# A graph and attention block: small tables kept on chip, two orders changed, and the second layer's initial rows stored in pass 1

## The chip, the core and the metric

The kernel runs on one core of a Trainium2 chip. The metric is the device time of one execution in microseconds; three executions of the kernel before gave 3562.02, 3562.14 and 3564.8 us, median 3562.14 us. All rows below come from one profiled execution that took 3564.51 us, with a span of 3562.8 us from its first to its last instruction.

## The reference, cut to what matters

```python
xn = layernorm(x)                                     # x: 50000 rows of 256, f32
def conv(t, W, b):                                    # 25000 edges, plus one loop per node
    deg  = segment_sum(ew, dst) + 1;  dinv = rsqrt(deg)
    norm = dinv[src] * ew * dinv[dst]                 # loops: dinv**2
    return segment_sum((t @ W)[src] * norm, dst) + b
t1  = 0.9 * conv(xn, W1, b1) + 0.1 * xn
gnn = 0.9 * conv(t1, W2, b2) + 0.1 * t1
q, k, v = split(xn @ Wqkv);  k = softmax(k, over the 50000 rows)
ctx = k.T @ v per head                                # 8 heads of 32
gate = sigmoid(gelu((xn*ln_g + ln_b) @ Wg1 + bg1) @ Wg2 + bg2)
mix  = (q @ ctx * gate) @ Wproj + bproj
x = x + gnn + mix
out = x + sign(sgn(y) @ sgn(w).T) * (|y| @ |w|.T) + bias,  y = layernorm(x)
```

(The reference writes the layer norm inside the gate and the last step with logarithms; the products are what the kernel computes.)

## The kernel before, in words

The 50000 rows go through the core in 98 tiles of 512 rows (128 partitions with 4 rows each). The last tile starts at row 49488, so that 44 of its partitions repeat rows of the tile before it. The edges, sorted by destination, lie as 128 partitions of 196; one pair of columns (256 edges) is handled with each tile. There is a setup and four passes over the tiles, each with its own block of instructions for every engine, and each closed before the next starts:

- **Setup** (names `i_`): the degree of every node by products of one-hot matrices (lines 348 to 361, TensorE line 459), its inverse root `dinv`, the weights in two parts each, and the tables `info_d` (for each edge its source, destination and weight), `drow_d` and `dinv_d` in DRAM.
- **Pass 1** (`g_`, lines 498 to 747): reads x, normalises it (`xn`, ScalarE), transposes it (TensorE), multiplies it with two matrices side by side (`pPQ`, 24 products of 512 columns and 4 of 256 for a tile) and stores `q_d` (the rows that the first layer's messages gather) and `h1_d` (the initial rows of that layer's sums). It also stores the scales and shifts of the layer norm (`st_d`), a factor for the gate (`r2_d`) and each edge's coefficient (`c1_d`).
- **Pass 2** (`k_`, lines 750 to 1081), the softmax pass: normalises x again, makes the keys, the running maximum, the exponentials and their sums; gathers messages from `q_d` and adds them into `h1_d` by indirect DMAs of GpSimd. On the side, `base` (line 863) makes `xb` = x + 0.01 xn on VectorE, and SP stores it as the initial rows of the second layer's sums, `agg2_d`.
- **Pass 3** (`m_`, lines 1084 to 1421): the gate and the projection, and the second layer's messages, gathered from `h1_d` and added into `agg2_d`.
- **Pass 4** (`f_`, lines 1424 to 1622): sums, the second layer norm and the last product. The change doesn't touch it.

The order on each engine is written by hand: each engine has a function `step(a)` for tile t, in which `a.ahead(k)` is tile t + k, and an engine does its instructions strictly in that order. `after(engine, semaphore, n)` lets an engine wait until a semaphore has reached n. A DMA adds 16 to its semaphore when it has landed. Buffers are rings: `a.u` is the tile's place in a ring of four, `a.b` in a ring of two, and `a.uses()` is how often the tile's place in a ring of two was used before.

The orders in pass 1, in step t: VectorE does `statistics(t+3)`, `rest(t+1)` (the lower part of the transposed tile), `first_step(t, 0..2)`, `shifts(t+3)`, `first_step(t, 3)`. The four `first_step`s (line 662) make the four parts of `h1` of tile t, each after ScalarE's `scaled` (line 734) has made the same part of `qs`, which waits for TensorE. SP does `load_x(t+4)`, `load_small(t+3)`, `store_roots(t+1)`, `store(t-1)`. `qs` and `h1` are rings of two:

```python
def load_small(a):                                                       # SP, line 526
    after(sp, h_r, ROWS * (a.t - 3))
    sp.dma_start(dv[a.u][:, :], tile_rows(dinv_d, a.t)).then_inc(small_in[a.u], 16)
    after(sp, c1_r, a.t - 3)
    sp.dma_start(info[a.u][:, :], of_pair(info_d, a.t)).then_inc(small_in[a.u], 16)
def first_step(a, r):                                                    # VectorE, line 656
    if r == 0:
        after(dve, rows_out[a.b], 32 * a.uses())
```

In pass 3 TensorE does, in step t: the gate's first product `pH`, the product `pO`, `edge_sums`, the gate's second product `pGt` (after VectorE's `rest_of_hidden`, line 1258), and both halves of `projection(t-1)`. VectorE does `coefs(t+1)`, `join(t-2, 1)`, `scale_hidden(t)` (line 1253, whose factor `hscale` it reads with a stride of four elements), `alike(t+1)`, `rest_of_hidden(t)`, `rest_of_messages(t+1)`, `gated(t)`, `join(t-1, 0)`, `rest_of_gated(t)`.

Of the kernel before, what the change touches and what calls it, by code (L numbers as in the profile page):

```python
# [9 lines left out]
KEEP = 0.1  # L10
# [4 lines left out]
P, ROWS = 128, 4  # L15
# [84 lines left out]
def build_gps(nc, x, src, dst, edge_weight, W1, b1, W2, b2, Wqkv, Wproj, bproj, ln_g, ln_b,  # L100
# [7 lines left out]
    with ExitStack() as ctx:  # L108
# [34 lines left out]
        st_d = dram("st_d", (TILES, P, 12))  # L143
# [18 lines left out]
        gsum, esum = sb("gsum", [P, 2, D]), sb("esum", [P, 2])  # L162

# [53 lines left out]
        with ExitStack() as s0:  # L217
# [30 lines left out]
            info_r, dstT_p, dstT_r, kept = sem("info_r"), sem("dstT_p"), sem("dstT_r"), sem("kept")  # L248
# [5 lines left out]
            def _(sp):  # L254
# [24 lines left out]
                sp.wait_ge(info_r, 1)  # L279
                sp.dma_start(info_d.rearrange("p t f -> p (t f)"), info[:, :, :].rearrange("p t f -> p (t f)")).then_inc(kept, 16)  # L280
# [4 lines left out]
                sp.dma_start(dinv_d.rearrange("(p c) a -> p (c a)", c=LO), dinv[:, :]).then_inc(kept, 16)  # L285
                sp.wait_ge(kept, 16 * 6)

            @block.gpsimd
            def _(pool):
# [4 lines left out]
                pool.iota(iota_lo[:, :], [[1, LO]], base=0, channel_multiplier=0, allow_small_or_imprecise_dtypes=True).then_inc(setup_pool, 1)  # L294
# [30 lines left out]
            def _(dve):  # L325
# [3 lines left out]
                ch = Chain(dve, dve_steps, 19, 0)  # L329
# [3 lines left out]
                ch.link(v.tensor_scalar(hi_i[:, :], dstf[:, :], 1.0 / LO, -0.5, ALU.mult, ALU.add))  # L333
                ch.now()
                ch.link(v.tensor_copy(hi[:, :], hi_i[:, :]))
                ch.now()
                ch.link(v.scalar_tensor_tensor(lo[:, :], hi[:, :], -float(LO), dstf[:, :], ALU.mult, ALU.add))
                ch.now()
                v.tensor_scalar(fix[:, :], lo[:, :], float(LO) - 0.5, None, ALU.is_gt)
                ch.link(v.tensor_scalar(hi_i[:, :], lo[:, :], -0.5, None, ALU.is_lt))  # L340
                ch.now()
                ch.link(v.tensor_tensor(fix[:, :], fix[:, :], hi_i[:, :], ALU.subtract))
                ch.now()
                ch.link(v.tensor_tensor(hi[:, :], hi[:, :], fix[:, :], ALU.add))
                ch.link(v.scalar_tensor_tensor(lo[:, :], fix[:, :], -float(LO), lo[:, :], ALU.mult, ALU.add))
                ch.now()
# [19 lines left out]
                dve.wait_ge(src_in, 32)  # L366
                v.tensor_copy(info[:, :, 0:2].bitcast(i32), by_pair(src_i))
                v.tensor_copy(info[:, :, 2:4].bitcast(i32), by_pair(dst_i))
                v.tensor_copy(info[:, :, 4:6], by_pair(dstf))
                v.tensor_copy(info[:, :, 6:8], by_pair(ew_all)).then_inc(info_r, 1)  # L370

                dve.wait_ge(deg_sum, 1)
                ch.link(v.tensor_scalar(deg[:, :], pB[:, 0:LO], 1.0, None, ALU.add))
# [5 lines left out]
                ch.link(v.reciprocal(dinv[:, :], droot[:, :]))  # L379
                ch.now()  # L380
                ch.link(v.tensor_tensor(dsq[:, :], dinv[:, :], dinv[:, :], ALU.mult))
                ch.link(v.tensor_tensor(dinv[:, :], dinv[:, :], dpos[:, :], ALU.mult))
# [5 lines left out]
                v.tensor_tensor(dinv[:, :], dinv[:, :], dsq[:, :], ALU.mult).then_inc(dinv_ready, 1)  # L388
# [20 lines left out]

                dve.wait_ge(setup_pe, 1)  # L410
# [40 lines left out]
            def _(pe):  # L451
# [3 lines left out]
                t.matmul(pB[:, 0:LO], zeros[:, 0:P], zeros[:, 0:LO], start=True, stop=False)  # L455

                def add_chunk(i, u):
                    pe.wait_ge(hot_ready, i * UN + u + 1)
                    t.matmul(pB[:, 0:LO], oneh[u][:, :], onel[u][:, :], start=False, stop=False).then_inc(hot_used, 1)
# [4 lines left out]
                t.matmul(pB[:, 0:LO], zeros[:, 0:P], zeros[:, 0:LO], start=False, stop=True).then_inc(deg_sum, 1)  # L464
# [33 lines left out]
        with ExitStack() as s1:  # L498
# [5 lines left out]
            r2 = ring1("r2", 4, [P, ROWS])  # L504
            xTh, xTl = ring1("xTh", 2, [P, 2, TILE], f32r), ring1("xTl", 2, [P, 2, TILE], f32r)
            qs, h1 = ring1("qs", 2, [P, ROWS, D]), ring1("h1", 2, [P, ROWS, HW])
            info, dvd, c1 = ring1("info", 4, [P, INFO]), ring1("dvd", 4, [P, 2]), sb1("c1", [P, TILES, 2])
            pT, pPQ = ps1("pT", [P, 2, TILE]), ps1("pPQ", [P, ROWS, 2 * D])

            x_in, small_in = sems("x_in", 4), sems("small_in", 4)  # L510
            rows_out, st_out, c1_out = sems("rows_out", 2), sems("st_out", 4), sem("c1_out")
            stat_steps, stat_r, root_r, nmr_steps, norm_r, xn_r = (
                sem("stat_steps"), sem("stat_r"), sem("root_r"), sem("nmr_steps"), sem("norm_r"), sem("xn_r"))
            xT_p, hi_r, lo_r, pq_p, q_r, h_r, hcol_r = (
                sem("xT_p"), sem("hi_r"), sem("lo_r"), sem("pq_p"), sem("q_r"), sem("h_r"), sem("hcol_r"))
            dvd_in, c1_r, zeroed = sem("dvd_in"), sem("c1_r"), sem("zeroed")
# [3 lines left out]
            def _(sp):  # L520
                def load_x(a):
                    if a.live():
                        after(sp, xn_r, a.t - 3)
                        sp.dma_start(flat(xt[a.u]), tile_rows(x, a.t)).then_inc(x_in[a.u], 16)

                def load_small(a):
                    if a.live():
                        after(sp, h_r, ROWS * (a.t - 3))
                        sp.sem_inc(carried_sp, 1)
                        sp.dma_start(dv[a.u][:, :], tile_rows(dinv_d, a.t)).then_inc(small_in[a.u], 16)  # L530
                        after(sp, c1_r, a.t - 3)
                        sp.dma_start(info[a.u][:, :], of_pair(info_d, a.t)).then_inc(small_in[a.u], 16)

                def store_roots(a):
                    if a.live():
                        sp.wait_ge(norm_r, a.t + 1)
                        sp.dma_start(of_tile(st_d, a.t), roots[a.u][:, :]).then_inc(st_out[a.u], 16)
                        row = r2_d[a.t:a.t + 1, :] if a.fixed() else r2_d[bass.ds(a.t, 1), :]
                        sp.dma_start(row.rearrange("a (p r) -> (a p) r", r=ROWS), r2[a.u][:, :]).then_inc(st_out[a.u], 16)

                def store(a):
                    if not a.live():
                        return
                    if a.fixed() and a.t == TILES - 1:

                        sp.wait_ge(rows_out[1 - a.b], 32 * (TILES // 2))
# [13 lines left out]
                for u in range(3):  # L560
                    load_small(At(0, u))
                store_roots(At(0, 0))
                walk(sp, step)
                store(At(24, 1))
                sp.wait_ge(c1_r, TILES)
                sp.dma_start(c1_d.rearrange("p t c -> p (t c)"), c1[:, :, :].rearrange("p t c -> p (t c)")).then_inc(c1_out, 16)
                for b in range(2):
                    sp.wait_ge(rows_out[b], 32 * (TILES // 2))
                for u in range(4):
                    n = len(range(u, TILES, 4))  # L570
                    sp.wait_ge(st_out[u], 32 * n)
                sp.wait_ge(c1_out, 16)

            @block.gpsimd
            def _(pool):
                def tile_roots(a):
# [4 lines left out]
                    after(pool, st_out[a.u], 32 * a.i)  # L581
                    pool_waits_done(pool)
                    pool.tensor_tensor(roots[a.u][:, 0:2 * ROWS], ve[a.u][:, :], minus_half[:, :], ALU.pow).then_inc(root_r, 1)  # L583

                def coefs(a):
# [24 lines left out]
                last.then_inc(zeroed, 1)  # L610
                walk(pool, step)
# [3 lines left out]
            def _(dve):  # L615
# [20 lines left out]
                def shifts(a):  # L636
# [9 lines left out]
                    v.tensor_tensor(r2[a.u][:, :], ve[a.u][:, 0:ROWS], roots[a.u][:, ROWS:2 * ROWS], ALU.mult).then_inc(norm_r, 1)  # L646
# [8 lines left out]

                def first_step(a, r):
# [8 lines left out]
                def step(a):  # L665
# [980 lines left out]
```

## Time and profile before

| what | us |
|---|---|
| median of three executions | 3562.14 |
| the profiled execution's own time | 3564.51 |
| its span | 3562.8 |
| TensorE busy | 3226.6 (91%) |
| VectorE busy | 2759.4 (77%) |
| ScalarE busy | 2132.1 (60%) |
| GpSimd busy | 1908.6 (54%) |

How to read the rows: PE is TensorE, PEld its weight loads, DVE is VectorE, ACT is ScalarE, POOL is GpSimd, SPq is the queue of SyncE, from which DMAs are issued. L662 is line 662 of the kernel before. `x4` is a count. `[0.43 <-DMA h_d<-g_h]` behind an instruction says how long its engine sat idle before it and what ended the idle time; a DMA is named by destination and source. The profile leaves buffer numbers and digits out of names, so that `h_d` is `h1_d`, `agg_d` is `agg2_d` and `g_h` is pass 1's `h1`. PEclk is the granted clock of TensorE as a share of 2.4 GHz.

### The profile page before, as it was taken

What the parts mean: (1) busy time and instruction counts of PE and PEld (TensorE: products, weight loads), DVE (VectorE), ACT (ScalarE), POOL (GpSimd) and SP (SyncE); (2) the same over time, 40 slices, a digit from 0 to 9 for tenths busy, and PEclk for the clock granted to TensorE, in tenths of its full rate; (3) what the DMA queues carried; (4) which work ended last, traced back from release to release, by engine and by line L of the source; (5) the groups of instructions that cost most, each with busy time, mean ns of one, the idle gap of its engine ahead of it and who ended that gap; (6) DMA issues with size and microseconds to landing.
All of it is one profiled execution on the core that took longest, in us unless ns stands there. A gap on an engine that the chain in (4) does not pass through costs nothing. (4 is left out here: it accounts for less than half of the span.)

```text
span 3562.8 us, 69895 instructions
## 1 busy us (share of the span) xinstructions
PE 3226.6 (91%) x17502; PEld 2718.1 (76%) x17502; DVE 2759.4 (77%) x7623; ACT 2132.1 (60%) x4024; POOL 1908.6 (54%) x1795
## 2 busy tenths in 40 slices
PE   8778888988979999999997999999999969999998
PEld 4467777777768888888886777777777757777777
DVE  8866666677668888888866777777777769999997
ACT  0055555555568888888863554545545447777776
POOL 0044444444446665666654555555555547777776
PEclk9889999999989999999998999999999989999999
DMA  1056666666589999999988999999999976777775
GB/s 43 8 163 198 199 198 198 198 205 201 191 276 321 319 316 316 318 322 318 317 247 278 294 294 291 295 294 294 294 292 296 293 221 226 248 248 248 248 248 183
DMA packets 467775, 887.02 MB, mean 249 GB/s; under 512 B 188661, under 2 KB 266422, under 8 KB 467726
## 3 DMA queue, kind: packets, MB, share of 16 engines
q1 hardware_dynamic: 386190, 781.92, 65.0%
q0 software_dynamic: 81536, 104.53, 14.7%
q8 instruction: 20, 0.33, 0.0%
q14 instruction: 29, 0.24, 0.0%
HBM read 470.27 MB, written 415.95 MB: 249 GB/s over the span
## 5 line engine op out<-in xcount | busy, mean ns | idle before, releaser
L1187 POOL DMA_INDIRECT agg_d<-m_comb,m_rowi x196 | 323.1, 1649 | 406.0 <-DMA agg_d<-m_comb,m_rowi 361.5
L844 POOL DMA_INDIRECT h_d<-k_comb,k_rowi x196 | 315.7, 1611 | 294.3 <-DMA h_d<-k_comb,k_rowi 160.9
L583 POOL TENSOR_TENSOR g_roots<-g_ve,minus_half 128x8 f32<-128x8 f32 x98 | 163.9, 1672 | 513.7 <-DVE g_ve L633 513.7
L1486 POOL TENSOR_TENSOR f_x2b<-f_x,ffnb_row 128x256 f32<-128x256 f32 x392 | 357.3, 940 | 134.8 <-issue 72.4
L1584 PE MATMUL f_pA<-wabsT,f_absx 128*128 128x256 f32 x1568 | 370.5, 379 | 0.0
L734 ACT ACTIVATE g_qs<-g_pPQ,g_dv 128x256 f32<-128x256 f32 x392 | 183.6, 468 | 303.7 <-DMA h_d<-g_h 246.2
L968 PE MATMUL k_pG<-k_xn,k_en 128*128 128x256 f32 x1568 | 354.8, 379 | 1.4 <-ACT k_en L1058 1.4
L1584 PEld LDWEIGHTS f_pA<-wabsT,f_absx 128*128 128x128 f32 x1568 | 297.6, 190 | 41.9
L203 PE MATMUL g_pPQ<-wpq_hi,g_xTh 128*128 128x512 f32 x784 | 320.3, 409 | 0.0
L968 PEld LDWEIGHTS k_pG<-k_xn,k_en 128*128 128x128 f32 x1568 | 290.3, 190 | 37.1 <-ACT k_en L1058 1.6
L203 PE MATMUL g_pPQ<-wpq_lo,g_xTh 128*128 128x512 f32 x784 | 312.7, 399 | 0.0
L203 PE MATMUL g_pPQ<-wpq_hi,g_xTl 128*128 128x512 f32 x784 | 311.2, 397 | 0.0
L662 DVE SCALAR_TENSOR_TENSOR g_h<-g_qs,g_dv,g_pPQ 128x256 f32<-128x256 f32 x392 | 188.2, 480 | 134.8 <-ACT g_qs L734 132.4
L716 ACT ACTIVATE g_xn<-g_xt,g_roots 128x256 f32<-128x256 f32 x392 | 232.7, 595 | 36.3 <-DVE g_r L646 36.3
L1264 DVE SCALAR_TENSOR_TENSOR m_yT<-m_gT,m_pO 128x1024 f32<-128x1024 f32 x98 | 119.7, 1221 | 171.4 <-issue 166.2
L1175 POOL DMA_INDIRECT m_xg<-h_d,m_info x196 | 204.9, 1045 | 76.3 <-issue 58.2
L832 POOL DMA_INDIRECT k_xg<-q_d,k_info x196 | 201.8, 1029 | 65.4 <-issue 59.7
L597 POOL DMA_INDIRECT g_dvd<-dinv_d,g_info x196 | 193.0, 984 | 62.5 <-issue 62.5
L203 PE MATMUL m_pZ<-wproj_hi,m_yTh 128*128 128x256 f32 x784 | 220.0, 281 | 0.0
L203 PE MATMUL m_pZ<-wproj_lo,m_yTh 128*128 128x256 f32 x784 | 219.7, 280 | 0.0
L203 PE MATMUL m_pZ<-wproj_hi,m_yTl 128*128 128x256 f32 x784 | 219.5, 280 | 0.0
L1015 ACT ACTIVATE k_xn<-k_xt,k_roots 128x256 f32<-128x256 f32 x392 | 212.6, 596 | 8.6 <-DMA k_roots<-st_d 8.6
(251 smaller groups left out, 9579.9 us busy)
## 6 DMA issues: line engine op xcount, KB each, us to landing
h_d<-g_h SPq DMA_DIRECT2D x98, 528.0 KB, 5.5
m_h<-h_d SPq DMA_DIRECT2D x98, 528.0 KB, 4.8
g_xt<-in_x SPq DMA_DIRECT2D x98, 512.0 KB
q_d<-g_qs SPq DMA_DIRECT2D x98, 512.0 KB, 4.4
k_xt<-in_x SPq DMA_DIRECT2D x98, 512.0 KB
xth_d<-k_xTh SPq DMA_DIRECT2D x98, 512.0 KB, 4.5
xtl_d<-k_xTl SPq DMA_DIRECT2D x98, 512.0 KB, 5.4
agg_d<-k_xb SPq DMA_DIRECT2D x98, 512.0 KB, 6.1
```

Of the source, the lines that this page charges most:

```text
L203: last = te.matmul(result, left(k, l), right(k, r), start=start and k == 0 and n == 0, stop=stop and k == 1 and n == len(PASSES) - 1)
L597: pool.indirect_dma_start(dvd[a.u][:, c:c + 1], None, dinv_d[:, :], where).then_inc(dvd_in, 16)
L662: v.scalar_tensor_tensor(h1[a.b][:, r, 0:D], qs[a.b][:, r, :], dv[a.u][:, r:r + 1], pPQ[:, r, 0:D], ALU.mult, ALU.add).then_inc(h_r, 1)
L716: done = a_.activation(xn[a.b][:, r, :], xt[a.u][:, r, :], ACT.Identity, bias=roots[a.u][:, 2 * ROWS + r:2 * ROWS + r + 1], scale=roots[a. ...
L832: pool.indirect_dma_start(xg[a.u][:, c, :], None, q_d[:, :], where).then_inc(g_in[a.u], 16)
L844: pool.indirect_dma_start(h1_d[:, :], where, comb[a.b][:, c, :], None, compute_op=ALU.add).then_inc(scattered, 16)
L968: last = te.matmul(pG[:, c, :], en[a.b][:, r, c * P:(c + 1) * P], xn[a.u][:, r, :], start=r == 0, stop=r == ROWS - 1)
L1015: last = a_.activation(xn[a.u][:, r, :], xt[a.u][:, r, :], ACT.Identity, bias=roots[a.u][:, 2 * ROWS + r:2 * ROWS + r + 1], scale=roots[a. ...
L1175: pool.indirect_dma_start(xg[a.u][:, c, :], None, h1_d[:, :], where).then_inc(g_in[a.u], 16)
L1187: pool.indirect_dma_start(agg2_d[:, :], where, comb[a.b][:, c, :], None, compute_op=ALU.add).then_inc(scattered, 16)
L1486: last = pool.tensor_tensor(x2b[a.b][:, r, :], x2[a.u][:, r, :], ffnb_row[:, :], ALU.add)
L1584: last = te.matmul(halves(pA)[:, r, :], absx[a.b][:, k, r * P:(r + 1) * P], wabsT[:, k, :], start=False, stop=r % 2 == 1 and k == 1)
```

## The change

**Tables on chip.** `info_all`, `dv_all`, `dd_all` and `st_all` are tiles that stay in the on-chip memory for the whole kernel. The per-tile DMAs from and to `info_d`, `c1_d`, `st_d` and of `dinv_d` go (SP's `load_small`, `store_roots`, most of `load_pair`); in their place GpSimd copies the tile's few columns into the small rings (`of_edges`, `of_degrees`, `keep_roots`, `of_roots`, 128 partitions of 4 to 12 elements each). For that, the degree table gets a new numbering (tile by tile), which takes a second division of the destinations in the setup, and a short detour of `dinv` through DRAM for the last tile. The gate's factors are collected on chip, transposed at the end of pass 1 and stored once, in an order that pass 3 reads without a stride.

**Orders.** In pass 3 TensorE does the first half of `projection(t-1)` before `pGt`, the second half behind it; VectorE does `join(t-1, 0)` before `gated(t)`.

**Initial rows.** `base` goes from pass 2 to pass 1, at the head of VectorE's step, for tile t + 1, with a ring of two; the store of `xb` becomes the first of three in SP's `store(t-1)`, and all three count on `rows_out`.

The diff's core (lines left out are marked):

```diff
@@ setup
+                def digits(upper, lower, number, base, less):
...
+                digits(quad, lo, dstf, ROWS, 0.375)
+                digits(tile_of, hi, quad, P, 0.4980)
+                ch.link(v.scalar_tensor_tensor(lo[:, :], tile_of[:, :], float(ROWS), lo[:, :], ALU.mult, ALU.add))
...
+                sp.dma_start(dinv_d.rearrange("(p c) a -> p (c a)", c=COLS), dinv).then_inc(dinv_out, 16)
+                sp.wait_ge(dinv_out, 16)
...
+                sp.dma_start(dv_all[REPEAT:P, TILES - 1, :], by_row[0:P - REPEAT, COLS - ROWS:COLS]).then_inc(tail_in, 16)
+                sp.dma_start(dv_all[0:REPEAT, TILES - 1, :], by_row[P - REPEAT:P, COLS - 2 * ROWS:COLS - ROWS]).then_inc(tail_in, 16)
...
+                dve.wait_ge(tail_in, 32)
+                v.tensor_tensor(dd_all[:, :, :], dv_all[:, :, :], dv_all[:, :, :], ALU.mult)
                 dve.wait_ge(setup_pe, 1)
@@ pass 1, SP
                 def load_x(a):
                     if a.live():
                         after(sp, xn_r, a.t - 3)
+                        after(sp, xb_r, a.t - 3)
                         sp.dma_start(flat(xt[a.u]), tile_rows(x, a.t)).then_inc(x_in[a.u], 16)
-                def load_small(a):
...
-                def store_roots(a):
...
                 def store(a):
...
+                    sp.wait_ge(xb_r, a.t + 1)
+                    sp.dma_start(tile_rows(agg2_d, a.t), flat(xb[a.b])).then_inc(rows_out[a.b], 16)
                     sp.wait_ge(q_r, ROWS * (a.t + 1))
                     sp.dma_start(tile_rows(q_d, a.t), flat(qs[a.b])).then_inc(rows_out[a.b], 16)
                     sp.wait_ge(h_r, ROWS * (a.t + 1))
                     sp.dma_start(tile_rows(h1_d, a.t), flat(h1[a.b])).then_inc(rows_out[a.b], 16)
                 def step(a):
                     load_x(a.ahead(4))
-                    load_small(a.ahead(3))
-                    store_roots(a.ahead(1))
                     store(a.ahead(-1))
...
                 walk(sp, step)
+                sp.wait_ge(r2T_r, 1)
+                sp.dma_start(r2_d[:, :], r2T[:, :]).then_inc(r2_out, 16)
                 store(At(24, 1))
@@ pass 1, GpSimd
                     tile_roots(a.ahead(3))
                     coefs(a.ahead(-1))
                     gathers(a)
+                    of_degrees(a.ahead(1))
+                    of_edges(a.ahead(1))
+                    keep_roots(a)
@@ pass 1, VectorE
+                def base(a):
+                    if not a.live():
+                        return
+                    dve.wait_ge(xn_r, a.t + 1)
+                    after(dve, rows_out[a.b], 48 * a.uses())
+                    v.scalar_tensor_tensor(xb[a.b][:, :, :], xn[a.b][:, :, :], KEEP * KEEP, xt[a.u][:, :, :], ALU.mult, ALU.add).then_inc(xb_r, 1)
                 def first_step(a, r):
                     if r == 0:
-                        after(dve, rows_out[a.b], 32 * a.uses())
-                        dve.wait_ge(small_in[a.u], 32 * (a.i + 1))
+                        after(dve, rows_out[a.b], 48 * a.uses())
+                        dve.wait_ge(dv_r, a.t + 1)
...
                 def step(a):
+                    base(a.ahead(1))
                     statistics(a.ahead(3))
                     rest(a.ahead(1))
                     first_step(a, 0)
@@ pass 1, ScalarE
                         after(act, xT_p, 2 * (a.t - 1))
+                        after(act, xb_r, a.t - 1)
@@ pass 2
                 def load_tile(a):
...
-                        sp.dma_start(roots[a.u][:, :], of_tile(st_d, a.t)).then_inc(x_in[a.u], 16)
-                def load_pair(a):
...
-                    sp.wait_ge(xb_r, a.t + 1)
-                    sp.dma_start(tile_rows(agg2_d, a.t), flat(xb[a.b])).then_inc(tile_out[a.b], 16)
...
                     scatters(a.ahead(-1))
                     gathers(a.ahead(3))
+                    of_roots(a.ahead(3))
+                    of_edges(a.ahead(4))
...
-                    base(a.ahead(1))
                     alike(a.ahead(1))
@@ pass 3
-                    by_row = [w[:, :].rearrange("p (r n) -> p r n", r=ROWS) for w in (hpre, pH)]
-                    v.tensor_tensor(by_row[0], by_row[1], hscale[a.u][:, :].rearrange("p (n r) -> p r n", r=ROWS), ALU.mult).then_inc(hpre_r, 1)
+                    v.tensor_tensor(hpre[:, :], pH[:, :], hscale[a.u][:, :], ALU.mult).then_inc(hpre_r, 1)
...
                     rest_of_messages(a.ahead(1))
+                    join(a.ahead(-1), 0)
                     gated(a)
-                    join(a.ahead(-1), 0)
                     rest_of_gated(a)
...
                     edge_sums(a)
+                    projection(a.ahead(-1), 0)
                     pe.wait_ge(hid_lo, a.t + 1)
...
-                    projection(a.ahead(-1))
+                    projection(a.ahead(-1), 1)
```

## Rows read from the trace of the kernel before

**Rows 1.** Windows: passes 1 and 3; length, busy time, PEclk, DMA share, GB/s.

```profile
core 0: us, PE busy (x) PEld busy (x) DVE busy (x) ACT busy (x) POOL busy (x), PEclk, DMA share, GB/s
...
180.00:984.50 804.50, 706.75 (x3528) 577.16 (x3528) 545.18 (x1960) 455.10 (x980) 376.42 (x396) 0.98 0.60 194
...
1876.00:2916.00 1040.00, 931.81 (x5312) 801.96 (x5312) 782.79 (x1870) 509.47 (x785) 549.18 (x490) 0.99 0.98 287
```

**Rows 2.** Waits in pass 1, 200 to 980 us: total, times, longest.

```profile
ACT g_qs L734 <- DMA h_d<-g_h: 246.2, 82, 4.7
PE g_pT L197 <- ACT g_xn L716: 82.9, 77, 2.6
SPq L532 <- POOL g_c L590: 309.0, 94, 4.6
```

**Rows 3.** Timeline of SP, middle of pass 1: start, duration, instruction.

```profile
606.26 0.33 SPq L532 DMA_DIRECT2D g_info<-info_d  x1
...
608.46 0.33 SPq L550 DMA_DIRECT2D h_d<-g_h  x1
```

**Rows 4.** Timeline of VectorE, one tile in the middle of pass 1.

```profile
601.61 1.40 DVE L624 BATCH_NORM_STATS2 g_stat<-g_xt 128x6 f32<-128x256 f32 x4
...
603.86 1.28 DVE L653 TENSOR_TENSOR g_xTl<-g_pT,g_xTh 128x512 fp32r<-128x512 f32 x2
...
608.25 0.16 DVE L642 SCALAR_TENSOR_TENSOR g_roots<-g_mv,g_roots 128x4 f32<-128x4 f32 x1
...
608.71 0.48 DVE L662 SCALAR_TENSOR_TENSOR g_h<-g_qs,g_dv,g_pPQ 128x256 f32<-128x256 f32 x1
```

**Rows 5.** Timeline of VectorE: last `first_step` of tile 0, two of tile 1, last of tile 97.

```profile
204.92 0.48 DVE L662 SCALAR_TENSOR_TENSOR g_h<-g_qs,g_dv,g_pPQ 128x256 f32<-128x256 f32 x1 [0.69 <-ACT g_qs L734]
...
208.80 0.87 DVE L662 SCALAR_TENSOR_TENSOR g_h<-g_qs,g_dv,g_pPQ 128x256 f32<-128x256 f32 x2
...
983.39 0.48 DVE L662 SCALAR_TENSOR_TENSOR g_h<-g_qs,g_dv,g_pPQ 128x256 f32<-128x256 f32 x1 [1.03 <-ACT g_qs L734]
```

**Rows 6.** Groups by line: `base`, `scale_hidden`, an unstrided product of its size; busy, mean ns.

```profile
L868 DVE SCALAR_TENSOR_TENSOR k_xb<-k_xn,k_xt 128x1024 f32<-128x1024 f32 x98 | 119.6, 1220 | 1.4 <-DMA agg_d<-k_xb 1.3
L1253 DVE TENSOR_TENSOR m_hpre<-m_pH,m_hscale 128x512 f32<-128x512 f32 x98 | 104.3, 1064 | 0.1
L653 DVE TENSOR_TENSOR g_xTl<-g_pT,g_xTh 128x512 fp32r<-128x512 f32 x196 | 126.1, 684 | 1.7 <-ACT g_xTh L727 1.6
```

**Rows 7.** Line L550, pass 1's store of `h1` (528 KB): issue to landing.

```profile
DMA to landing us min/median/max: 3.5/5.5/7.0
```

**Rows 8.** Line L1455, pass 4's store of `out` (512 KB): issue to landing.

```profile
DMA to landing us min/median/max: 2.6/3.0/3.9
```

**Rows 9.** Timeline of TensorE: first and last group of a tile's work, pass 1.

```profile
608.37 1.09 PE L197 MATMUL g_pT<-ident,g_xn 128*128 128x128 f32 x8 [0.77 <-ACT g_xn L716]
...
615.24 0.27 PE L701 MATMUL g_pPQ<-s_parts,ones 128*128 128x256 f32 x1
```

**Rows 10.** Timeline of TensorE behind its longest stall of pass 1.

```profile
968.17 1.97 PE L197 MATMUL g_pT<-ident,g_xn 128*128 128x128 f32 x8 [2.42 <-ACT g_xn L716]
```

**Rows 11.** Windows: the inside of pass 2, columns as in Rows 1.

```profile
1010.00:1850.00 840.00, 839.39 (x4799) 743.02 (x4800) 685.10 (x2016) 676.93 (x1537) 502.57 (x380) 1.00 1.01 315
```

**Rows 12.** Waits of TensorE in pass 3, 1910 to 2900 us.

```profile
PE m_pGt L1358 <- DVE m_hid_s L1258: 90.0, 94, 1.2
```

**Rows 13.** Timeline of the setup: the division of the destinations, and its end.

```profile
13.28 0.26 DVE L333 TENSOR_SCALAR i_hi_i<-i_dstf 128x196 int32<-128x196 f32 x1
...
15.80 0.29 DVE L353 TENSOR_SCALAR i_oneh<-i_iota_hi,i_hi 128x128 f32<-128x128 f32 x1
...
157.41 0.47 SPq L285 DMA_DIRECT2D dinv_d<-i_dinv  x1
...
159.65 0.68 DVE L411 COPY i_w1T<-i_pT 128x512 f32<-128x512 f32 x1
```

**Rows 14.** Timeline of GpSimd: the first gather of pass 3.

```profile
1882.38 1.01 POOL L1175 DMA_INDIRECT m_xg<-h_d,m_info  x1 [15.77 <-DMA m_drow<-drow_d]
```

More of the change, by code:

```diff
@@ L338, in _ @@
[L338 to L345, printed above, removed]
@@ L346, in _ @@
-                ch.now()
+                ch.link(v.tensor_copy(gidx[:, :], quad[:, :]))
                 def hot(i, u):
@@ L366, in _ @@
                 dve.wait_ge(src_in, 32)
+                ch.now()
                 v.tensor_copy(info[:, :, 0:2].bitcast(i32), by_pair(src_i))
[L368 removed]
+                v.tensor_copy(info[:, :, 2:4].bitcast(i32), by_pair(gidx))
                 v.tensor_copy(info[:, :, 4:6], by_pair(dstf))
[L370 removed]
+                v.tensor_copy(info[:, :, 6:8], by_pair(ew_all))
                 dve.wait_ge(deg_sum, 1)
[L373 removed]
+                ch.link(v.tensor_scalar(deg[:, :], pB[:, 0:COLS], 1.0, None, ALU.add))
                 ch.now()
@@ L559, in _ @@
                     load_x(At(0, u))
-                for u in range(3):
-                    load_small(At(0, u))
-                store_roots(At(0, 0))
                 walk(sp, step)
+                sp.wait_ge(r2T_r, 1)
+                sp.dma_start(r2_d[:, :], r2T[:, :]).then_inc(r2_out, 16)
                 store(At(24, 1))
-                sp.wait_ge(c1_r, TILES)
-                sp.dma_start(c1_d.rearrange("p t c -> p (t c)"), c1[:, :, :].rearrange("p t c -> p (t c)")).then_inc(c1_out, 16)
                 for b in range(2):
[L568 to L572, printed above, removed]
+                    sp.wait_ge(rows_out[b], 48 * (TILES // 2))
+                sp.wait_ge(r2_out, 16)
             @block.gpsimd
@@ L680, in _ @@
                 rest(At(0, 0))
+                base(At(0, 0))
                 dve.wait_ge(zeroed, 1)
@@ L704, in _ @@
                 walk(pe, step)
+                pe.wait_ge(norm_r, TILES)
+                for r in range(ROWS):
+                    last = te.transpose(pT[0:TILES, 0, r * P:(r + 1) * P], r2[:, :, r], ident[:, :])
+                last.then_inc(r2_p, 1)
             @block.scalar
@@ L832, in gathers, with of_roots @@
                         pool.indirect_dma_start(xg[a.u][:, c, :], None, q_d[:, :], where).then_inc(g_in[a.u], 16)
+                def of_roots(a):
+                    if not a.live():
+                        return
+                    after(pool, xn_r, a.t - 3)
+                    pool_waits_done(pool)
+                    pool.tensor_copy(roots[a.u][:, :], of_pair(st_all, a.t)).then_inc(roots_r, 1)
                 def scatters(a):
@@ L848, in step @@
                     gathers(a.ahead(3))
+                    of_roots(a.ahead(3))
+                    of_edges(a.ahead(4))
+                for u in range(3):
+                    of_roots(At(0, u))
+                for u in range(4):
+                    of_edges(At(0, u))
                 for b in range(2):
@@ L861, in _ @@
                 v = nc.vector
-                def base(a):
-                    if not a.live():
-                        return
-                    dve.wait_ge(xn_r, a.t + 1)
-                    after(dve, tile_out[a.b], 48 * a.uses())
-                    v.scalar_tensor_tensor(xb[a.b][:, :, :], xn[a.u][:, :, :], KEEP * KEEP, xt[a.u][:, :, :], ALU.mult, ALU.add).then_inc(xb_r, 1)
                 def alike(a):
@@ L1166, in _, with of_edges @@
             def _(pool):
+                def of_edges(a):
+                    if not a.live():
+                        return
+                    after(pool, row_r, a.t - 3)
+                    after(pool, mlo_r, a.t - 3)
+                    pool_waits_done(pool)
+                    pool.tensor_copy(info[a.u][:, :], of_pair(info_all, a.t)).then_inc(info_r, 1)
                 def gathers(a):
@@ L1199, in step @@
                     gathers(a.ahead(3))
-                    squares(a)
+                    of_degrees(a)
+                    of_edges(a.ahead(4))
+                for u in range(4):
+                    of_edges(At(0, u))
                 for u in range(3):
@@ L1331, in edge_sums, with projection @@
                     last.then_inc(comb_p, 1)
-                def projection(a):
+                def projection(a, half):
                     if not a.live():
@@ L1337, in projection @@
                     parts = (yTh[a.b], yTl[a.b])
-                    for half in range(2):
-                        after(pe, zb_r, ROWS * (a.t - 1) + 2 * half + 2)
-                        te.matmul(pZ[:, half, :], ones[:, :], c_parts[:, :, :].rearrange("p a n -> p (a n)"), start=True, stop=False)
-                        for r in (2 * half, 2 * half + 1):
-                            last = product(te, halves(pZ)[:, r, :], rows_of(parts, r), whole(wproj_s), False, r % 2 == 1)
-                        last.then_inc(z_p, 1)
+                    after(pe, zb_r, ROWS * (a.t - 1) + 2 * half + 2)
+                    te.matmul(pZ[:, half, :], ones[:, :], c_parts[:, :, :].rearrange("p a n -> p (a n)"), start=True, stop=False)
+                    for r in (2 * half, 2 * half + 1):
+                        last = product(te, halves(pZ)[:, r, :], rows_of(parts, r), whole(wproj_s), False, r % 2 == 1)
+                    last.then_inc(z_p, 1)
                 def step(a):
-                    pe.wait_ge(xT_in[a.u], 48 * (a.i + 1))
+                    pe.wait_ge(xT_in[a.u], 64 * (a.i + 1))
                     after(pe, hpre_r, a.t)
```

236 lines of the change are left out of this document (120 added, 116 removed).

## The prediction

> **What bounds the kernel now.** I read the windows by pass first, then the waits of each pass, then the timelines of single engines at one tile, and the groups by line for durations. Each pass has a bound of its own.
>
> Pass 1 takes 804.5 us for 98 tiles, and neither TensorE (706.75 us busy) nor the DMA engines (share 0.60) fill it [rows 1]. The pace is 8.03 us a tile: the last `first_step` starts at 204.92 us in tile 0 and at 983.39 us in tile 97, so 778.5 us for 97 tiles [rows 5]. TensorE's own work on a tile, from the first transpose at 608.37 to the end of the last product at 615.51 us, is 7.1 us [rows 9]. The rest is a chain through SP. SP waits for GpSimd's coefficients (309.0 us in 94 waits) and stands there with the stores behind it: it issues the load of `info` at 606.26 and the store of `h1` only at 608.46 us [rows 2, 3]. ScalarE then waits for that store's landing before it may write the same buffer (246.2 us in 82 waits), and TensorE for ScalarE (82.9 us) [rows 2].
>
> Pass 2 is TensorE's: of 840 us inside it, 839.39 us are busy at a granted clock of 1.00 (2.4 GHz) [rows 11]. What leaves SP and VectorE there saves nothing by itself.
>
> Pass 3 takes 1040 us with TensorE 931.81 us busy [rows 1]. TensorE waits 90.0 us in 94 waits for `hid_s` [rows 12]; the loop runs gate product, Tanh, `gated`, its two parts, `coefs`, `join`, `scale_hidden`, Gelu, `rest_of_hidden`, and again the gate product. VectorE and ScalarE set it.
>
> **The change part by part.**
>
> *Setup: +7 us.* The second `digits` repeats the chain between 13.28 and 15.80 us, 2.5 us [rows 13], and three more small steps make it 3.3 us. VectorE's wait for the tail of `dinv` comes ahead of the copy at 159.65 us. The table is issued to DRAM at 157.41 us; two trips of about 2.5 us (a store of half a megabyte lands in 2.6 us at best [rows 8]) end near 162.7 us, 3 us after that copy, and the squares add 0.6 us. Nothing hides this, as TensorE's products wait for the copy.
>
> *Pass 1, what goes: the stall through SP.* Without `load_small` and `store_roots` SP no longer waits for coefficients, so the stores go out when their data are there. By itself this would leave TensorE's 7.1 us.
>
> *Pass 1, what comes late next: VectorE waits for a store that it has only just released.* In step t VectorE begins with `base(t+1)`. It waits for `rows_out` of the ring place of tile t+1, which is that of tile t-1, at 48 a use: all three stores of tile t-1, not that of `xb` alone. The last of these, `h1`, waits for `first_step(t-1, 3)`, and this is the very instruction before `base(t+1)` on VectorE. So VectorE can't begin step t until that store has been issued and has landed. Queued behind the wait are the statistics, `rest`, all four `first_step`s and `shifts`, and behind them TensorE (for `h_r` and `lo_r`) and ScalarE (for the shifts). Before, the same instructions waited for the store two tiles back only at `first_step`, after the statistics and `rest`, and in a ring of two that is one step of slack.
>
> The new period is therefore VectorE's work plus the landing. The work, from the statistics to the end of the last `first_step`: 2.25 us to `rest` (601.61 to 603.86), 1.28 for `rest`, about 0.15 for the small copy, three `first_step`s at 0.40 when nothing holds them up (two take 0.87 us together), 0.46 for `shifts` and 0.48 for the last: 5.8 us [rows 4, 5]. `base` adds 1.22 us [rows 6]: 7.0 us. GpSimd's `pow` for the shifts runs beside `rest` and the rows; its three new small copies a tile fit in, as GpSimd was busy 376 of 804 us [rows 1].
>
> The landing of `h1` took between 3.5 and 7.0 us, median 5.5 [rows 7], but there with the store of `qs` just ahead of it and the next load of x just behind. Now x is loaded after `base`, at the step's start, `xb` goes next, and `qs` some microseconds before `h1`, as TensorE runs ahead; `h1` then travels nearly alone. The nearest row for that is the store of `out` with 3.0 us [rows 8]. I take 3.5 us; bounds 3.0 and 5.5. The period is 7.0 + 3.5 = 10.5 us, 2.47 us more than before, and 97 of them make +240 us (+191 at 3.0, +434 at 5.5).
>
> The Trainium skill (DMA: Bandwidth & Descriptors, "Anatomy of one DMA — SWDGE (gpsimd) path") gives 2.0 us and the bytes at 436 GB/s for one transfer, measured on the other issuing path; for these 540,672 bytes that is an estimate of 3.2 us. By it the total would be about 3740 us, and the row of `out` agrees with it better than that of `h1` itself.
>
> TensorE doesn't become the bound: 7.1 us of work in 10.5. ScalarE isn't either, with 4.6 us busy a tile (455.10 by 98) [rows 1].
>
> *End of pass 1: +2 us.* Four transposes and a copy precede the store of the gate's factors, and this the last three stores of rows.
>
> *Pass 2: -4 us.* The inside stays TensorE's. Only its start gets shorter, as the first gather no longer waits for two small loads and the first load of each tile isn't queued behind others. It can't be under 0 nor over some 8 us. If GpSimd's copies came late, TensorE would show it; they add two small copies a tile to 502.57 busy of 840 us [rows 11].
>
> *Pass 3: -36 and -5 us.* `scale_hidden` takes 1.064 us with its stride; a product of the same size without one, `rest` in pass 1, takes 0.684 [rows 6]. It lies on the loop: 0.38 us for 97 tiles is 36 us. The earlier `projection` fills TensorE's idle 0.95 us but doesn't stand in the loop, so it gives nothing: `join` moves into VectorE's wait for Tanh, and Gelu, Tanh and the two parts are as long as before. Bounds: 0, if the DMA engines (share 0.98 [rows 1]) hold the pass, and -90, if TensorE's idle time went whole [rows 12]. The first gather, at 1882.38 us after 15.77 us of waiting [rows 14], goes out some 5 us earlier with its table on chip, and the first tile waits for it.
>
> *Pass 4: 0.* None of its code changes.
>
> **Sum.** 3564.5 + 7 + 240 + 2 - 4 - 36 - 5 = 3768.5 us against the profiled execution's 3564.51 us. That was 2.4 us over the median of the runs shown, so I predict 3766 us.
>
> **Rivals.**
>
> *The stall isn't there.* If `base` found its buffer free, pass 1 would run at TensorE's 7.1 us: 0.93 us less for 97 tiles, -90 us, and the total would be 3564.5 + 7 - 90 + 2 - 4 - 36 - 5 - 2.4 = 3436 us, faster. For it speaks that VectorE's 7.0 us would just fit beside TensorE's, and that the same `base` cost 1.4 us of idle time in all of pass 2 [rows 6]. But there its store came from an instruction a whole step back. It decides at a landing of 0.1 us behind the last row, for 7.0 us of work; no row has that. Even at 1.03 us (the old pace) the kernel would only be level in pass 1.
>
> *The landing stays at 5.5 us.* The stores and the load of x would have to meet as before. Pass 1 +434 us: 3960 us.
>
> *TensorE falls to its lower clock in every gap.* With 3.4 us of idle time in each tile it stands still longer than in its longest stall of the old pass, 2.42 us, behind which eight transposes took 1.97 us instead of 1.09 (1.2 GHz instead of 2.4) [rows 9, 10]. A tile at 1.2 GHz throughout would take 14.2 us, and 97 times 6.2 us more than before make 598 us and 4124 us in all. Against it: a part of a tile at that clock, say 3 us, costs 1.5 us, and 8.6 us still fit into 10.5 without touching VectorE's chain. The Trainium skill (TensorE: Matmul & The Clock Gate, "HAM oscillation — how this bites in real kernels") describes such a fall in loops that wait for transfers; the row of 1.97 us agrees.
>
> *Pass 3 gives nothing,* as its DMA engines hold it: 36 us more, 3802 us.
>
> **How the numbers follow.** The stall with a landing near 3.5 us (3.0 to 4.5, 3717 to 3863 us): 0.72. With 5.5 us: 0.12. Pass 3 without its gain: 0.05, inside the range. The lower clock: 0.03. No stall: 0.07. Level by chance: 0.01. The range 3690 to 3930 us holds the landings from 3.0 to 5.2 us, with a little for a larger gain in pass 3. A difference of 0.2% (7 us) is about what can be told from none: faster 0.07, same 0.01, slower 0.92.
>
> **What would show it.** Right: `base` in pass 1 idle before it about 3.5 us a tile, 300 to 400 us in all, put down to the DMA `h_d<-g_h`; pass 1 near 1045 us with VectorE under 70% busy and TensorE about 70%; SP's wait for coefficients gone; pass 2 as long as before; `scale_hidden` near 0.69 us and pass 3 near 1000 us. Wrong: `base` with no idle time before it, a pass 1 under 804 us, or TensorE's waits in pass 1 put down to something other than VectorE and ScalarE behind it.

## The result, and the profile after

The changed kernel takes 3689.5 us (median of 4 runs, 3687.0 to 3691.6), the kernel before beside it 3562.1 us: a ratio of 1.0356, 95% interval 1.0338 to 1.0374, slower by 127 us. Forecast were 3766 us and a range from 3690 us on: direction, place and mechanism are as forecast, the forecast slowdown is 76 us too large, and the time lies half a microsecond under the range.

Windows of the profile after, of passes 1, 2 (inside) and 3 (inside), with the columns of [rows 1, 11]:

```profile
core 0: us, PE busy (x) PEld busy (x) DVE busy (x) ACT busy (x) POOL busy (x), PEclk, DMA share, GB/s
187.00:1166.00 979.00, 762.96 (x3532) 622.49 (x3532) 623.59 (x2058) 482.67 (x981) 425.79 (x690) 0.92 0.60 211
1195.00:2020.00 825.00, 825.00 (x4729) 730.60 (x4728) 565.92 (x1891) 667.23 (x1514) 533.27 (x563) 1.00 0.93 254
2070.00:3020.00 950.00, 900.19 (x5168) 776.98 (x5167) 717.55 (x1819) 487.64 (x768) 564.83 (x569) 1.00 1.00 305
```

Pass 1 has grown from about 805 to 979 us, with VectorE busy for 64% of it and TensorE for 78%. Pass 2 is TensorE's as before.

The groups by line (busy, mean ns, then the idle time ahead of them and what ended it) and VectorE's timeline of one tile show where:

```profile
L688 DVE SCALAR_TENSOR_TENSOR g_xb<-g_xn,g_xt 128x1024 f32<-128x1024 f32 x98 | 120.1, 1226 | 295.2 <-DMA h_d<-g_h 295.2
L1287 DVE TENSOR_TENSOR m_hpre<-m_pH,m_hscale 128x512 f32<-128x512 f32 x98 | 67.1, 685 | 0.0
```

```profile
601.08 1.23 DVE L688 SCALAR_TENSOR_TENSOR g_xb<-g_xn,g_xt 128x1024 f32<-128x1024 f32 x1 [2.94 <-DMA h_d<-g_h]
602.22 1.40 DVE L651 BATCH_NORM_STATS2 g_stat<-g_xt 128x6 f32<-128x256 f32 x4
...
604.48 1.29 DVE L680 TENSOR_TENSOR g_xTl<-g_pT,g_xTh 128x512 fp32r<-128x512 f32 x2
605.68 0.16 DVE L694 COPY g_h<-g_dv 128x4 f32<-128x4 f32 x1
605.75 1.26 DVE L696 SCALAR_TENSOR_TENSOR g_h<-g_qs,g_dv,g_pPQ 128x256 f32<-128x256 f32 x3
...
607.41 0.48 DVE L696 SCALAR_TENSOR_TENSOR g_h<-g_qs,g_dv,g_pPQ 128x256 f32<-128x256 f32 x1
610.96 1.23 DVE L688 SCALAR_TENSOR_TENSOR g_xb<-g_xn,g_xt 128x1024 f32<-128x1024 f32 x1 [3.08 <-DMA h_d<-g_h]
```

From the start of `base` to the end of the last `first_step` VectorE has no gap worth the name: 601.08 to 607.89, 6.81 us. Then it stands for 3.08 us until the store of `h1` has landed. SP's timeline shows that store leaving 4.3 us behind its neighbours (start, duration):

```profile
602.54 0.35 SPq L547 DMA_DIRECT2D g_xt<-in_x  x1
603.20 0.33 SPq L556 DMA_DIRECT2D agg_d<-g_xb  x1
603.75 0.33 SPq L558 DMA_DIRECT2D q_d<-g_qs  x1
608.06 0.33 SPq L560 DMA_DIRECT2D h_d<-g_h  x1
```

The 127 us come apart at instructions that both kernels have (profiled executions, start to start; before and after):

| stretch | before | after | difference |
|---|---|---|---|
| setup, to tile 0's last `first_step` | 204.9 | 211.7 | +6.8 |
| pass 1, 97 tiles | 778.5 | 949.7 | +171.2 |
| from there to pass 2's first load | 5.0 | 7.1 | +2.1 |
| to the first maximum of pass 2 | 18.9 | 16.1 | -2.8 |
| 97 tiles of pass 2 | 846.7 | 847.7 | +1.0 |
| to the first `scale_hidden` | 40.4 | 31.9 | -8.5 |
| 97 tiles of pass 3 | 1005.5 | 962.4 | -43.1 |
| from there to the end of pass 4 | 662.8 | 663.3 | +0.4 |

### The profile page after: what moved, and what is told of

It is laid out like the page before. It is cut to its first block and busy times, and to the rows that moved or that the text cites. A ratio compares the mean times of both kernels' runs of the same rounds, so it can differ in the third digit from the quotient of the medians.

```text
span 3689.8 us, 68873 instructions
## 1 busy us (share of the span) xinstructions
PE 3280.2 (89%) x17506; PEld 2762.3 (75%) x17506; DVE 2685.0 (73%) x7635; ACT 2149.7 (58%) x4025; POOL 2027.2 (55%) x2383
## 5 line engine op out<-in xcount | busy, mean ns | idle before, releaser
L1219 POOL DMA_INDIRECT agg_d<-m_comb,m_rowi x196 | 332.5, 1697 | 339.1 <-ACT m_comb L1436 273.3
L204 PE MATMUL g_pPQ<-wpq_hi,g_xTh 128*128 128x512 f32 x784 | 336.6, 429 | 1.0 <-DVE g_h L696 1.0
L688 DVE SCALAR_TENSOR_TENSOR g_xb<-g_xn,g_xt 128x1024 f32<-128x1024 f32 x98 | 120.1, 1226 | 295.2 <-DMA h_d<-g_h 295.2
L204 PE MATMUL g_pPQ<-wpq_lo,g_xTh 128*128 128x512 f32 x784 | 326.7, 417 | 0.0
L198 PE MATMUL g_pT<-ident,g_xn 128*128 128x128 f32 x784 | 127.1, 315 | 223.3 <-DVE g_xTl L680 196.5
L204 PE MATMUL g_pPQ<-wpq_hi,g_xTl 128*128 128x512 f32 x784 | 324.6, 414 | 0.0
L198 PEld LDWEIGHTS g_pT<-ident,g_xn 128*128 128x128 f32 x784 | 101.1, 161 | 251.2 <-issue 170.4
L931 DVE TENSOR_REDUCE k_blkmax<-k_pK 128x2 f32<-128x1024 f32 x98 | 120.0, 1225 | 184.1 <-PE k_pK L204 184.1
L1207 POOL DMA_INDIRECT m_xg<-h_d,m_info x196 | 216.6, 1105 | 60.0 <-issue 60.0
L769 ACT ACTIVATE g_xTh<-g_pT 128x512 fp32r<-128x512 f32 x196 | 109.8, 596 | 230.5 <-PE g_pT L198 230.4
```

The source lines that it names most:

```text
L198: last = te.transpose(area[:, c, r * P:(r + 1) * P], rows_tile[:, r, c * P:(c + 1) * P], ident[:, :])
L204: last = te.matmul(result, left(k, l), right(k, r), start=start and k == 0 and n == 0, stop=stop and k == 1 and n == len(PASSES) - 1)
L1207: pool.indirect_dma_start(xg[a.u][:, c, :], None, h1_d[:, :], where).then_inc(g_in[a.u], 16)
L1219: pool.indirect_dma_start(agg2_d[:, :], where, comb[a.b][:, c, :], None, compute_op=ALU.add).then_inc(scattered, 16)
```

## The experiments

Theory: pass 1's period is VectorE's own work plus the landing of the `h1` store that it has only just released, because `base` waits for three stores where it needs one. Rivals: the extra 512 KB a tile congest the DMA engines; the extra work on VectorE by itself sets the period; TensorE at its lower clock sets it. All ratios are to the kernel before on the same chip (3553 to 3556 us there, against 3562 us beside the changed kernel).

**own_sem: the store of `xb` gets its own semaphore.**

```
-  sp.dma_start(tile_rows(agg2_d, a.t), flat(xb[a.b])).then_inc(rows_out[a.b], 16)
+  sp.dma_start(tile_rows(agg2_d, a.t), flat(xb[a.b])).then_inc(xb_out[a.b], 16)
   # base:
-  after(dve, rows_out[a.b], 48 * a.uses())
+  after(dve, xb_out[a.b], 16 * a.uses())
   # the waits for q and h1 go from 48 to 32
```

> The store of xb gets a semaphore pair of its own; base waits for that store alone, and the q and h1 stores keep the old pair. Nothing else is changed. Theory (VectorE's wait for the h1 store that it has just released): the 295 us in front of base go, pass 1's period falls from 9.79 us to TensorE's or VectorE's own work, 7.1 to 7.4 us, and the total to about 3435 to 3460 us, under both kernels. Rival (the extra 512 KB store a tile congests the DMA engines in pass 1): the same bytes travel, so the period stays near 9.8 us and the total near 3690 us; a weak form, in which 2.1 MB a tile at pass 2's 254 GB/s set 8.3 us, gives 3545 us. Rival (TensorE's lower clock behind each gap sets the period): without gaps the clock is back, so this can't be told from the theory by the total, only by the wait that goes.

Measured: 3456.7 us, ratio 0.9727 (0.9708 to 0.9745), as expected; period 7.36 us a tile. The same line now reads:

```profile
L690 DVE SCALAR_TENSOR_TENSOR g_xb<-g_xn,g_xt 128x1024 f32<-128x1024 f32 x98 | 120.2, 1227 | 41.4 <-DMA agg_d<-g_xb 39.4 <-issue 0.6
```

The bytes and the instructions are those of the changed kernel, and 2.43 us a tile are gone, 236 us over 97 tiles: it was the wait, not the traffic and not the work.

**late_base: the shared semaphore stays, `base` moves behind `rest`.**

```
-  base(a.ahead(1))
   statistics(a.ahead(3))
   rest(a.ahead(1))
+  base(a.ahead(1))
```

> The shared semaphore and its count of 48 stay; base(t+1) only moves behind the statistics and rest(t+1) in VectorE's step, so some 3.55 us of VectorE's work lie between the last first_step and the wait. Theory: the landing of the h1 store (about 2.9 us) is over by then, the wait is nearly nothing, and pass 1 runs as with a semaphore of its own: period 7.1 to 7.4 us, total 3435 to 3460 us. Rival (DMA congestion, or VectorE's extra work itself): nothing is removed, total near 3690 us.

Measured: 3636.1 us, ratio 1.0235 (1.0216 to 1.0253): 176 us above the upper end of what I had expected from the theory. The wait shrank only from 295 to 237 us. SP's timeline says why, and the row of DMA issues (last column: median us to landing) by how much:

```profile
608.14 0.35 SPq L547 DMA_DIRECT2D g_xt<-in_x  x1
608.80 0.33 SPq L556 DMA_DIRECT2D agg_d<-g_xb  x1
609.33 0.33 SPq L558 DMA_DIRECT2D q_d<-g_qs  x1
610.22 0.67 SPq L560 DMA_DIRECT2D h_d<-g_h  x1
```

```profile
h_d<-g_h SPq DMA_DIRECT2D x98, 528.0 KB, 5.8
```

The load of x waits for `base`, and SP works in order, so `xb` and `q` of the last tile stood behind it; all four transfers now leave within 2.1 us, and `h1` lands 5.8 us after its issue instead of about 3. So some 3.5 us of work in front of the wait didn't cover it. My expectation had taken the landing for a constant. Which of the three transfers in front lengthens it, the run doesn't show.

**late_stores_first: late_base, with SP's stores ahead of its load.**

```
-  load_x(a.ahead(4))
   store(a.ahead(-1))
+  load_x(a.ahead(4))
```

> As late_base, and SP's step issues the stores of the last tile ahead of the load of x instead of behind it. In late_base SP stood at the load of x (for base) with xb and q queued behind it, so x, xb, q and h1 went out within 2.1 us and h1's store landed about 5.6 us after issue. Here xb and q can leave as soon as they are made, and h1 leaves with only a load of x behind it. Theory (the wait is the h1 store's landing, and the landing is set by what leaves just ahead of it): landing back to 3 to 3.7 us, covered by the 3.55 us of work in front of base; period 7.3 to 7.7 us, total 3450 to 3500 us. Rival (the shared semaphore costs about 2.5 us a tile wherever base stands): total stays near 3636 us.

Measured: 3442.3 us, ratio 0.9688 (0.9673 to 0.9703), a little below the expected 3450 to 3500. The shared semaphore costs little here, as the group of `base` and the same DMA row show:

```profile
L688 DVE SCALAR_TENSOR_TENSOR g_xb<-g_xn,g_xt 128x1024 f32<-128x1024 f32 x98 | 119.7, 1222 | 38.9 <-DMA h_d<-g_h 37.2 <-ACT g_xn L758 1.5
```

```profile
h_d<-g_h SPq DMA_DIRECT2D x98, 528.0 KB, 3.4
```

One line in SP's order is worth 194 us, by way of the landing: it falls from 5.8 to 3.4 us, and `base`'s wait by 198 us in all. Here the shared count of 48 and all the bytes are still there, and the stall is nearly gone.

**xb_last: the store of `xb` issued behind that of `h1`.**

```
-  sp.dma_start(tile_rows(agg2_d, a.t), flat(xb[a.b]))...   # ahead of q
   sp.dma_start(tile_rows(h1_d, a.t), flat(h1[a.b]))...
+  sp.dma_start(tile_rows(agg2_d, a.t), flat(xb[a.b]))...
```

> SP issues the store of xb after that of h1 instead of ahead of q; the shared semaphore stays. Theory: base now waits for two transfers in a row, h1 and then xb, so the wait grows from 3.0 us by the second one's bytes, about 1.5 us; period 11.3 us, total about 3835 us (3780 to 3870). Rival (congestion by bytes): the same bytes in another order, total within 30 us of 3690 us.

Measured: 3810.6 us, ratio 1.0721 (1.0701 to 1.0740), within the expected 3780 to 3870. The wait is now for the second of two transfers that leave 0.4 us apart, 415.7 us in all, or 1.2 us more a tile:

```profile
L688 DVE SCALAR_TENSOR_TENSOR g_xb<-g_xn,g_xt 128x1024 f32<-128x1024 f32 x98 | 120.1, 1225 | 415.7 <-DMA agg_d<-g_xb 410.9 <-ACT g_xn L758 4.8
```

**quarter_base: one of `base`'s four rows.**

```
-  v.scalar_tensor_tensor(xb[a.b][:, :, :], xn[a.b][:, :, :], KEEP * KEEP, xt[a.u][:, :, :], ...)
+  v.scalar_tensor_tensor(xb[a.b][:, 0, :], xn[a.b][:, 0, :], KEEP * KEEP, xt[a.u][:, 0, :], ...)
```

> base computes one of its four rows (three rows of xb are left out of the computation and stay zero); the store of the whole xb stays. Theory (period = VectorE's work + landing): the work term falls by about 0.87 us (1.226 to about 0.36), the wait stays near 3.0 us, period 8.9 us, total about 3605 us. Rival (DMA congestion): all bytes still travel, total near 3690 us. Rival (TensorE or ScalarE sets the period): total near 3690 us.

Measured: 3609.0 us, ratio 1.0158 (1.0140 to 1.0176), for about 3605 expected.

```profile
L689 DVE SCALAR_TENSOR_TENSOR g_xb<-g_xn,g_xt 128x256 f32<-128x256 f32 x98 | 41.6, 425 | 290.1 <-DMA h_d<-g_h 287.7 <-POOL g_h L635 2.5
```

```profile
h_d<-g_h SPq DMA_DIRECT2D x98, 528.0 KB, 2.7
```

The work falls by 0.80 us, the wait stays (290 of 295 us), and the period falls from 9.79 to 8.92 us: the two terms add, and no engine beside VectorE holds the pass.

**no_move: the tables and orders alone, `base` and its store back in pass 2.** The diff is the inverse of the change's parts for `xb`.

> Tables on chip and the orders of the change alone: base and the store of xb are back in pass 2. Theory: pass 1 runs near TensorE's 7.1 to 7.4 us a tile and pass 2 stays TensorE's, as its VectorE and SP had room for base before; total 3440 to 3465 us, within 15 us of own_sem, that is, the move by itself is worth next to nothing. Rival (base in pass 2 costs time there, so the move pays once its wait is gone): total 3480 us or more.

Measured: 3412.1 us, ratio 0.9603 (0.9589 to 0.9618), the fastest of all: 28 us under the expected range and 45 us under own_sem, where I had expected them level. Inside pass 1 TensorE has no idle time left, and pass 2 hides `base` (from its first to its last maximum 846.7 us in the kernel before and 847.7 in no_move, with it; 847.7 in the changed kernel and 846.1 in own_early_first, without):

```profile
250.00:850.00 600.00, 599.11 (x3112) 504.80 (x3111) 458.83 (x1725) 417.84 (x864) 368.48 (x601) 1.00 0.65 228
1000.00:1750.00 750.00, 750.00 (x4300) 664.11 (x4299) 610.61 (x1806) 604.09 (x1372) 515.22 (x507) 1.00 1.02 314
```

So the changed kernel is the sum of a gain of 4% and a move that costs nearly twice that.

**own_strided and own_order: own_sem with pass 3's old stride, or its old order.**

```
-  v.tensor_tensor(hpre[:, :], pH[:, :], hscale[a.u][:, :], ALU.mult)
+  v.tensor_tensor(by_row[0], by_row[1], hscale[a.u][:, :].rearrange("p (n r) -> p r n", r=ROWS), ALU.mult)
```

> own_sem with scale_hidden's operands strided again as before the change (the scale factors then meet other rows than they should). Theory: 0.38 us on pass 3's loop for each of 97 tiles, 37 us more than own_sem's 3457: about 3494 us. Rival (pass 3 is held by its DMA engines or by TensorE): no change, 3457 us.

```
-  projection(a.ahead(-1), 0)      # ahead of the gate product
   ...                             # gate product
+  projection(a.ahead(-1), 0)
   projection(a.ahead(-1), 1)
   # VectorE: gated ahead of join(a.ahead(-1), 0) again
```

> own_sem with pass 3's old order: projection whole behind the gate product, join behind gated. Theory of the prediction (the new order gives nothing, the contiguous scale_hidden all): 3457 us, within 6 us of own_sem. Rival (the new order is what made pass 3 gain 43 us instead of 36): 3464 us; if it carries the gain, 3490 us or more.

Measured: 3494.5 us, ratio 0.9833 (0.9818 to 0.9848), and 3457.9 us, ratio 0.9728 (0.9715 to 0.9742), both as expected from the theory. The times of `scale_hidden` in own_sem, own_strided and own_order (ns least/median/most, first and last start):

```profile
L1289 DVE TENSOR_TENSOR m_hpre<-m_pH,m_hscale x98: 677/683/689, 1831.9 to 2794.0; 128x512 f32<-128x512 f32 x98
```

```profile
L1290 DVE TENSOR_TENSOR m_hpre<-m_pH,m_hscale x98: 1060/1075/1089, 1827.9 to 2827.3; 128x512 f32<-128x512 f32 x98
```

```profile
L1289 DVE TENSOR_TENSOR m_hpre<-m_pH,m_hscale x98: 673/681/692, 1831.2 to 2794.7; 128x512 f32<-128x512 f32 x98
```

The 97 tiles take 962.1, 999.4 and 963.5 us: the stride carries 37.3 us, the order 1.4 us. About 4 of the 43 us that pass 3 gained are neither's; their cause stays open. The windows of pass 3 in own_strided and own_sem (the last two columns are DMA share and GB/s):

```profile
1835.00:2820.00 985.00, 898.25 (x5162) 775.88 (x5161) 754.28 (x1818) 485.94 (x766) 566.77 (x568) 1.00 0.95 293
1840.00:2785.00 945.00, 896.97 (x5149) 775.16 (x5150) 714.16 (x1810) 484.26 (x764) 563.24 (x568) 1.00 1.00 305
```

**own_early and own_early_first: what holds own_sem at 7.36 us.** The first puts GpSimd's copy of the degrees ahead of its gathers, the second also SP's stores ahead of its load.

```
+  of_degrees(a.ahead(1))
   tile_roots(a.ahead(3))
   coefs(a.ahead(-1))
   gathers(a)
-  of_degrees(a.ahead(1))
```

> own_sem, and GpSimd's copy of the degrees (of_degrees) moves from behind the gathers to the front of its step. In own_sem ScalarE waited 170 us in 72 waits for that copy, and VectorE 37 us for its own xb store. Theory (with its own semaphore, what holds pass 1 at 7.33 us a tile is this late copy): the ScalarE wait goes, the period falls toward TensorE's 7.0 us, total 3425 to 3445 us. Rival (the wait lies beside TensorE's work and holds nothing): 3457 us as before.

> own_early, and SP issues the stores ahead of the load of x as in late_stores_first. Theory: xb's store leaves earlier, the rest of VectorE's wait for it goes too, pass 1 is TensorE's 7.0 us a tile, and the total is level with no_move: 3412 to 3425 us. Rival (the 2.1 MB a tile in pass 1, or base on VectorE, hold it above TensorE's pace): 3440 us or more.

Measured: 3445.6 us, ratio 0.9679 (0.9662 to 0.9696), and 3426.5 us, ratio 0.9637 (0.9622 to 0.9652). ScalarE's row in own_sem and in own_early:

```profile
L778 ACT ACTIVATE g_qs<-g_pPQ,g_dv 128x256 f32<-128x256 f32 x392 | 183.8, 469 | 244.3 <-POOL g_dv L599 176.2 <-PE g_pPQ L739 66.8
```

```profile
L778 ACT ACTIVATE g_qs<-g_pPQ,g_dv 128x256 f32<-128x256 f32 x392 | 186.2, 475 | 202.6 <-PE g_pPQ L739 202.6
```

The 176 us of waiting for that copy are gone, and the period only falls from 7.36 to 7.23 us, 12 us in all (a little less than expected): the rest of that wait had held nothing up. The second edit takes most of what `base` still waits (37.6 to 8.3 us) and brings the period to 7.01 us; its time is 1.5 us over the range that I had expected. It stays 14 us over no_move: 6 us in pass 1, where no_move has 6.95 us a tile, and 7 us between the passes (28.8 for 22.0 us from pass 1's last row to pass 2's first maximum). For most of the 7 us the traces point to GpSimd: in both kernels, and in own_sem and own_early too, pass 2's first load leaves 7.1 us behind GpSimd's last instruction of pass 1, and that one starts 4.5 us behind pass 1's last `first_step` in own_early_first, about 1.5 us ahead of it in no_move. No run tests this.

## Why the prediction was right or wrong, point by point

- *The wait* stood where it was put: `base` before `h_d<-g_h`, 295 us, just under the 300 to 400 us named as a sign. own_sem and late_stores_first show the cause from two sides: own_sem gives `xb` a semaphore of its own, late_stores_first keeps the shared one and puts work in front of the wait and the stores ahead of the load. Both keep the traffic.
- *The step that failed is the landing term of the sum, "I take 3.5 us".* It measured 3.0 us a tile (295.2 by 98) from the end of the last `first_step`, 48 us less over the pass. The prediction had a row for a store that travels nearly alone, 3.0 us [rows 8], said that `h1` would, and still leaned half a microsecond toward the crowded rows [rows 7]. The work term, 7.0 us, measured 6.81 in the tile shown, and period less wait gives 6.78: another 20 us. Together 0.7 us on 97 tiles: 69 of the 76 us; pass 3 gave 11 us more than forecast, and the other terms take 3 us back. With a landing of 3.0 us alone the sum would have given 3717 us, inside the range. The medians from issue to landing of `h1` were 2.7 us in quarter_base and 3.0 us in own_sem. The estimate of 3.2 us by the Trainium skill (DMA: Bandwidth & Descriptors, "Anatomy of one DMA — SWDGE (gpsimd) path"), whose fit is for the other issuing path, was nearer than my value.
- *The rival "no stall", 3436 us,* supposed that pass 1 would run at TensorE's pace if `base` found its buffer free. own_sem was 3457 and own_early_first 3427 us, so its price was about right, and its condition was not met.
- *The rival "landing 5.5 us"* was not the changed kernel, but late_base shows that its mechanism is real: 5.8 us as soon as the four transfers leave together.
- *TensorE's lower clock* came and cost nothing that shows in the period. The timeline of TensorE in the changed kernel, behind 2.70 us of idle time, and the windows of that stretch and the next (granted clock third from the end):

```profile
605.91 1.44 PE L198 MATMUL g_pT<-ident,g_xn 128*128 128x128 f32 x8 [2.70 <-DVE g_xTl L680]
...
608.00 0.63 PE L204 MATMUL g_pPQ<-wpq_hi,g_xTl 128*128 128x512 f32 x1
608.43 0.63 PE L204 MATMUL g_pPQ<-wpq_hi,g_xTh 128*128 128x512 f32 x1
...
610.14 0.40 PE L204 MATMUL g_pPQ<-wpq_lo,g_xTh 128*128 128x512 f32 x1
610.37 0.40 PE L204 MATMUL g_pPQ<-wpq_hi,g_xTl 128*128 128x512 f32 x1
```

```profile
605.80:608.60 2.80, 2.69 (x12) 2.43 (x13) 1.94 (x8) 1.68 (x3) 2.33 (x4) 0.62 0.91 370
608.60:612.10 3.50, 3.50 (x15) 2.83 (x14) 1.14 (x1) 1.45 (x4) 0.93 (x4) 0.82 0.40 156
```

  Products come 0.43 us apart at first (1.2 GHz) and 0.23 us later (2.4 GHz). That quarter_base shortens the period by all that it takes from VectorE shows that TensorE had room for it.
- *Pass 3:* the stride's 36 us measured 37.3, the order's nothing 1.4; its start gave 8.5 instead of 5. *Setup, end of pass 1, start and inside of pass 2:* +6.8, +2.1, -2.8 and +1.0, for +7, +2, -4 and 0.
- *What the prediction didn't see* is how much the rest of the change was worth by itself. It priced pass 1 without the stall at 7.1 us a tile; no_move has 6.95, and is 24 us under the 3436 us: 15 us by that period, 6 us by the chip, on which the kernel before took 3556 us too.

## What to carry to other kernels

Where an engine waits on a count that several stores share, look for the store that was released last, and by whom: if the waiting engine itself released it a moment ago, the period becomes its work plus a landing, however far back the buffer's own store lies. Price such a landing by what leaves the queue just ahead of it in the new order, from a row of a store in the same situation; it is not a property of the transfer. And before work is moved out of a stage, ask whether that stage pays for it: pass 2 had hidden `base` all along.

## What the runs showed of the hardware

- The same 528 KB store from the same queue landed in 3.4 us (late_stores_first) and 5.8 us (late_base), medians, and these two kernels differ in SP's order alone; in quarter_base, where it leaves 3.5 us behind the others, it landed in 2.7 us. A 512 KB store issued 0.4 us behind it (xb_last) made the wait 1.2 us longer, not a whole landing.
- A DMA share near 1.00 was not by itself the bound. From own_strided to own_sem pass 3 got shorter by nearly all that VectorE's product did (0.38 of 0.39 us a tile), though the share rose with it from 0.95 at 293 GB/s to 1.00 at 305.
- A VectorE product of 128x512 f32 whose one factor, in SBUF, is read at a stride of four elements took 1073 ns (own_strided, mean), for 683 ns without the stride (own_sem); its other factor, in PSUM, and its result have no stride in either.
